# Layer statistics of the last batches moved across two stage boundaries, and the first batch prepared ahead of the blanks

**Trace summary.** One profiled execution on the slowest core, in us unless ns is written; L12 is line 12 of the kernel. 1 busy time (PEld: TensorE's weight loads), 2 busy tenths in 40 slices (PEclk: granted clock), 3 DMA queues, 4 the chain that ended last, 5 costly groups with the idle time before them and its releaser, 6 DMA issues. The chain is left out here.

```text
span 4916.3 us, 106442 instructions
## 1 busy us (share of the span) xinstructions
PE 4586.0 (93%) x42579; PEld 2033.3 (41%) x42579; DVE 3655.1 (74%) x6356; ACT 3150.1 (64%) x3450; POOL 2325.2 (47%) x2279
## 2 busy tenths in 40 slices
PE   5999969999999999999999979999999999999965
PEld 3433423333333333333333334444444444444433
DVE  4677756666666666666666678888888888888878
ACT  2444426666666666666666638888888888888844
POOL 3455553333333323233333346666666666666656
PEclk9999979999999999999999979999999999999966
DMA  4212100000000000000000000000000000000001
GB/s 102 69 52 69 35 1 1 1 1 1 1 1 1 1 1 1 1 1 1 1 1 1 1 1 2 2 2 2 2 2 2 2 2 2 2 3 2 2 7 28
DMA packets 43624, 51.44 MB, mean 10 GB/s; under 512 B 33416, under 2 KB 33544, under 8 KB 43144
## 3 DMA queue, kind: packets, MB, share of 16 engines
q1 hardware_dynamic: 40440, 44.03, 3.4%
q10 hardware_dynamic: 2704, 0.72, 0.1%
HBM read 39.73 MB, written 4.19 MB: 9 GB/s over the span
## 5 line engine op out<-in xcount | busy, mean ns | idle before, releaser
L1716 DVE TENSOR_REDUCE a_mp<-psum 128x1 f32<-128x512 f32 x2072 | 1324.8, 685 | 667.8 <-PE psum L1593 654.1
L2442 DVE TENSOR_REDUCE f_mp<-psum 128x1 f32<-128x512 f32 (+2 forms) x2352 | 1472.7, 684 | 187.1 <-PE psum L2264 171.0
L1561 ACT ACTIVATE a_prob<-psum,escale 128x1024 f32<-128x1024 f32 x1024 | 1086.3, 1110 | 524.6 <-PE psum L1642 524.6
L2224 ACT ACTIVATE f_prob<-psum,escale_f 128x1024 f32<-128x1024 f32 x1152 | 1247.2, 1112 | 217.1 <-PE psum L2341 108.4
L1650 PE MATMUL psum<-a_prob,a_v 128*64 128x512 f32 x4104 | 994.2, 605 | 0.0
L2078 POOL TENSOR_SCALAR f_hi<-f_raw,part 128x512 f16<-128x512 f32 x324 | 506.2, 1562 | 393.8 <-ACT f_raw L2182 387.5
L2264 PE MATMUL psum<-f_kf,f_qf 64*128 64x512 f16 (+2 forms) x3658 | 652.6, 307 | 40.1 <-DVE f_mp L2442 31.2
L1481 POOL TENSOR_TENSOR a_u<-a_og,a_inv 128x512 f32<-128x512 f32 x129 | 134.4, 1042 | 1167.4 <-DVE a_inv L1731 1167.4
L2354 PE MATMUL psum<-f_prob,f_vh 128*32 128x512 f32 (+3 forms) x6144 | 614.7, 495 | 9.3 <-DVE f_oc L2464 7.3
L2333 PE MATMUL psum<-f_qf,f_kf 64*128 64x512 f16 (+3 forms) x3074 | 505.5, 327 | 18.9 <-ACT f_og L2187 18.2
L1650 PEld LDWEIGHTS psum<-a_prob,a_v 128*64 128x64 f32 x4104 | 249.0, 136 | 505.1 <-issue 501.5
(11 more groups left out here) (448 smaller groups left out, 6942.4 us busy)
## 6 DMA issues: line engine op xcount, KB each, us to landing
idx<-in_itok_BS_dram SPq DMA_DIRECT2D x36, 512.0 KB, 6.0
idx<-in_itok_BS_dram SPq DMA_DIRECT2D x54, 256.0 KB, 6.9
idx<-in_x_dram SPq DMA_DIRECT2D x18, 256.0 KB, 3.6
a_qh<-a_rowT SPq DMA_DIRECT2D x258, 1.0 KB
out_dram<-h SPq DMA_DIRECT2D x16, 256.0 KB, 2.6
f_qf<-f_rowT SPq DMA_DIRECT2D x130, 4.0 KB, 1.7
wd<-in_L_ffn_Wd_dram SPq DMA_DIRECT2D x2, 256.0 KB
bd<-in_L_ffn_bd_dram ACTq DMA_DIRECT2D x16, 2.0 KB
```

The costliest lines, as they stand in the source:

```text
L1561: act.activation(prob[:, part], k.psum[:, pair:pair + 2].rearrange("p b n -> p (b n)"), ACT.Exp, scale=k.escale[:]).then_inc(s.read, 1)
L1716: dve.tensor_reduce(mp[:, tg % 2, t + 4 * r, c:c + 1], bank_of(j + r), X, ALU.max)\
L2224: act.activation(prob[:, u % NPF], k.psum[:, pair:pair + 2], ACT.Exp, scale=k.escale_f[:])\
L2442: dve.tensor_reduce(side[:, at[0]:at[-1] + 1:step], bank_of(j + r)[:, 0:len(at) * width].rearrange("p (a b) -> p a b", b=width), X, ALU.ma ...
```

**Old kernel.**

| | us |
|---|---|
| median of 3 runs | 4917.46 |
| lowest and highest of them | 4916.64, 4920.51 |
| profiled execution, its own time | 4918.01 |
| profiled execution, its span | 4916.3 |

**Reference program.**

```python
def _layernorm(x, axis=-1, eps=1e-05):
    m = jnp.mean(x, axis=axis, keepdims=True)
    v = jnp.var(x, axis=axis, keepdims=True)
    return (x - m) / jnp.sqrt(v + eps)
...
def reference(...):       # x: tokens of 16 batches x 1024, C = 64
    ...
    h = _L0_tok_ref(x, ...)                                   # embeddings, ternary linear, layer norm
    h = h + _L0_attn_ref(_layernorm(h, axis=-1), ...)         # linear attention, 8 heads
    h = h + _L0_ffn_ref(_layernorm(h, axis=-1), ...)          # 8 experts, each token takes one
    h = h + _L1_attn_ref(_layernorm(h, axis=-1), ...)         # softmax attention, 8 heads of 64
    h = h + _L1_ffn_ref(_layernorm(h, axis=-1), ...)          # causal attention per group, gates, small layers
    return h
```

**Change tried.** In `layer0` the moments of the last two batches are left out, and root and reciprocal cover the first 14 batches. The next stage takes these moments on VectorE at its beginning, with `cen` as their scratch tile, and root and reciprocal of these two batches after them. On GpSimd of that stage the preparation of the first batch and its splits stand ahead of the blanks, and TensorE waits for the blanks (`s.clear`) only before its first scores. At the end of `attention1` the root for all batches stands ahead of ScalarE's last copy; the statistics of the last batch are taken in `feedforward1`, on VectorE behind the split of the first tokens, their root on ScalarE behind the starting stream, their reciprocal behind the starting maxima. No arithmetic is added or removed but that the root and reciprocal for `layer0` come in two pieces each.

```diff
--- before.py
+++ after.py
@@ -702,6 +702,7 @@
         s.d = k.sem("l0_d")
         s.clear = k.sem("l0_clear")
         E = {name: k.sem("l0_" + name) for name in L_EVENTS}
+        k.moment, k.moment_at, k.var4, k.sd4 = E["wsel"], PAIRS_, E["var4"], E["sd4"]
 
         def first(pair):
             return isinstance(pair, int) and pair == 0
@@ -877,8 +878,9 @@
                         slot(n, i + 1, i)
                 for n in range(L_SLOTS):
                     slot(n, None, PAIRS_ - 1)
-                done("var4", NB)
-                act.activation(k.rstd[:, 0:NB * T], k.rstd[:, 0:NB * T], ACT.Sqrt, bias=k.eps_ln[:], scale=1.0 / C)\
+                early = slice(0, (NB - 2) * T)
+                done("var4", NB - 2)
+                act.activation(k.rstd[:, early], k.rstd[:, early], ACT.Sqrt, bias=k.eps_ln[:], scale=1.0 / C)\
                    .then_inc(E["sd4"], 1)
 
             @block.tensor
@@ -1232,7 +1234,7 @@
                             scaled(front, j, 2, xn3[:, j]).then_inc(E["xn3"], 1)
                     if front is not None and n == 9:
                         compare(front + 1, 1)
-                    if back is not None and n == 9:
+                    if front is not None and back is not None and n == 9:
                         for j in range(2):
                             moments(link, back, j)
 
@@ -1253,7 +1255,7 @@
                 for n in range(L_SLOTS):
                     slot(link, n, None, PAIRS_ - 1)
                 done("sd4", 1)
-                dve.reciprocal(k.rstd[:, 0:NB * T], k.rstd[:, 0:NB * T])
+                dve.reciprocal(k.rstd[:, 0:(NB - 2) * T], k.rstd[:, 0:(NB - 2) * T])
 
 
 A_BANKS = (4, 5, 7)
@@ -1352,7 +1354,7 @@
         rowT = sb("a1_rowT", [T, 2, P], FP16)
         cen = sb("a1_cen", [P, T, C], F32)
 
-        s = Parts()
+        s = k.late = Parts()
         s.clear = k.sem("a1_clear")
         s.p = k.sem("a1_p")
         s.prep = k.sem("a1_prep")
@@ -1491,19 +1493,19 @@
                     passed(pool, k.seen, s.cen, n + 1)
                     pool.tensor_tensor(cen[:], cen[:], cen[:], ALU.mult).then_inc(s.squared, 1)
 
+                pool.sem_inc(s.summed, 1)
+                pool.sem_inc(s.scaled, 2)
+                prepare_batch(0, 0, 0)
+                split_x(0, 0, 1)
+                split_q(0, 0, 2)
+                split_q(1, 1, 3)
                 pool.memset(k.h[:, 0:T], 0.0).then_inc(s.clear, 1)
                 pool.memset(k.h[:, (NB + 1) * T:], 0.0).then_inc(s.clear, 1)
                 pool.memset(k.mean[:, NB * T:], 0.0).then_inc(s.clear, 1)
                 pool.memset(k.rstd[:, NB * T:], 0.0).then_inc(s.clear, 1)
                 pool.memset(prob[:, 6:8], 0.0).then_inc(s.clear, 1)
                 pool.memset(v[:, 1], 0.0).then_inc(s.clear, 1)
-                pool.sem_inc(s.summed, 1)
-                pool.sem_inc(s.scaled, 2)
                 pool.wait_ge(s.clear, 6)
-                prepare_batch(0, 0, 0)
-                split_x(0, 0, 1)
-                split_q(0, 0, 2)
-                split_q(1, 1, 3)
                 for i in range(NB // 2):
                     for x in range(AROUND):
                         G = i * AROUND + x
@@ -1544,6 +1546,9 @@
                     act.wait_ge(s.pv, NAV * G + NAV)
                     act.activation(un[:], ps[A_SUM], ACT.Copy).then_inc(s.copied, 1)
 
+                late = slice((NB - 2) * T, NB * T)
+                act.wait_ge(k.var4, NB)
+                act.activation(k.rstd[:, late], k.rstd[:, late], ACT.Sqrt, bias=k.eps_ln[:], scale=1.0 / C).then_inc(k.sd4, 1)
                 for n, (kind, of, part) in enumerate(A_START_STREAM):
                     act.wait_ge(s.made, n + 1)
                     read_out(0, -1, kind, of + 1, 2 * (n % 2))
@@ -1562,13 +1567,12 @@
                                            ACT.Exp, scale=k.escale[:]).then_inc(s.read, 1)
                             if part == A_COPY_AT:
                                 copy_out(G)
+                act.wait_ge(s.var, NB)
+                act.activation(k.rstd_f[:, 0:NB * T], k.rstd_f[:, 0:NB * T], ACT.Sqrt, bias=k.eps_ln[:], scale=1.0 / C)\
+                   .then_inc(s.root, 1)
                 copy_out(NB * HEADS)
                 act.wait_ge(s.made, SS + SR * (NB // 2) + 2)
                 read_out(NB // 2, 0, "out", -1, 2 * ((SS + 1) % 2))
-                for n, at in ((NB, slice(0, NB * T)), (NB + 1, slice(NB * T, (NB + 1) * T))):
-                    act.wait_ge(s.var, n)
-                    act.activation(k.rstd_f[:, at], k.rstd_f[:, at], ACT.Sqrt, bias=k.eps_ln[:], scale=1.0 / C)\
-                       .then_inc(s.root, 1)
 
             @block.tensor
             def _(pe):
@@ -1657,13 +1661,13 @@
                                      rhs=k.ones[:, 0:1].to_broadcast([P, HALF]), start=True, stop=True,
                                      skip_group_check=True)
                 last.then_inc(s.pv, NAV - sum(at >= T for at in A_VALUES_AT))
-                pe.wait_ge(s.clear, 6)
                 for n, (kind, of, part) in enumerate(A_START_STREAM):
                     if n > 1:
                         pe.wait_ge(s.read, n - 1)
                     make(0, -1, kind, of + 1, part, 2 * (n % 2))
                 for j, kind, of, part in START:
                     task(0, -1, j, kind, of + 1, part, (0, 1), "start")
+                pe.wait_ge(s.clear, 6)
                 pe.wait_ge(s.row_in, 96)
                 pe.wait_ge(s.read, SS - 1)
                 make(0, 0, "exp", 0, 0, 2 * (SS % 2))
@@ -1743,6 +1747,24 @@
                     dve.wait_ge(s.squared, n + 1)
                     dve.tensor_reduce(k.rstd_f[:, ds(n * T, T)], cen[:], X, ALU.add).then_inc(s.var, 1)
 
+                def moments(b, n):
+
+                    here, mean = k.h[:, (b + 1) * T:(b + 2) * T], k.mean[:, b * T:(b + 1) * T]
+                    dve.tensor_reduce(mean, here, X, ALU.add).then_inc(k.moment, 1)
+                    dve.wait_ge(k.moment, n + 1)
+                    dve.tensor_scalar(mean, mean, 1.0 / C, None, ALU.mult).then_inc(k.moment, 1)
+                    dve.wait_ge(k.moment, n + 2)
+                    dve.tensor_tensor(cen[:], here, wide(mean, C), ALU.subtract).then_inc(k.moment, 1)
+                    dve.wait_ge(k.moment, n + 3)
+                    dve.tensor_tensor(cen[:], cen[:], cen[:], ALU.mult).then_inc(k.moment, 1)
+                    dve.wait_ge(k.moment, n + 4)
+                    dve.tensor_reduce(k.rstd[:, b * T:(b + 1) * T], cen[:], X, ALU.add).then_inc(k.var4, 1)
+
+                late = slice((NB - 2) * T, NB * T)
+                for side in range(2):
+                    moments(NB - 2 + side, k.moment_at + 4 * side)
+                dve.wait_ge(k.sd4, 2)
+                dve.reciprocal(k.rstd[:, late], k.rstd[:, late])
                 dve.sem_inc(s.maxima, 2)
                 dve.sem_inc(s.row_done, 1)
                 for j, kind, of, part in START:
@@ -1762,16 +1784,6 @@
                 dve.wait_ge(s.root, 1)
                 dve.reciprocal(k.rstd_f[:, early], k.rstd_f[:, early])
                 inverses(1, NB * HEADS, SS + SR * (NB // 2) + 1)
-                means(NB, NB * HEADS + 2)
-                here = k.h[:, NB * T:(NB + 1) * T]
-                late = slice(NB * T, (NB + 1) * T)
-                dve.wait_ge(s.mean, NB + 1)
-                dve.tensor_tensor(cen[:], here, wide(k.mean_f[:, late], C), ALU.subtract).then_inc(s.cen, 1)
-                dve.wait_ge(s.cen, NB + 1)
-                dve.tensor_tensor(cen[:], cen[:], cen[:], ALU.mult).then_inc(s.squared, 1)
-                variances(NB)
-                dve.wait_ge(s.root, 2)
-                dve.reciprocal(k.rstd_f[:, late], k.rstd_f[:, late])
 
 
 F_BANKS = (4, 5, 7)
@@ -2202,6 +2214,9 @@
                     if n == 1:
                         act.wait_ge(s.clear, 4)
                     read_out(0, -1, kind, of + 1, part, 2 * (n % 2))
+                act.wait_ge(k.late.var, NB + 1)
+                act.activation(k.rstd_f[:, NB * T:(NB + 1) * T], k.rstd_f[:, NB * T:(NB + 1) * T], ACT.Sqrt, bias=k.eps_ln[:],
+                               scale=1.0 / C).then_inc(k.late.root, 1)
                 for a in range(2):
                     act.wait_ge(res.turned, a + 1)
                     act.activation(res.xT[:, a], k.psum[:, 2 * a:2 * a + 2].rearrange("p b n -> p (b n)"), ACT.Copy).then_inc(res.copied, 1)
@@ -2505,6 +2520,23 @@
                         dve.tensor_tensor(to[:, half * HALF:(half + 1) * HALF], raw[:, (r // 2) % 2, half], hi[:, r % 2],
                                           ALU.subtract).then_inc(s.laid, 1)
 
+                late, last = k.late, slice(NB * T, (NB + 1) * T)
+                latest = pr[:, 0:T].rearrange("p t l d -> p t (l d)")
+
+                def late_statistics():
+
+                    mean = k.mean_f[:, last]
+                    dve.wait_ge(late.summed, NB * HEADS + 2)
+                    dve.tensor_reduce(mean, k.h[:, last], X, ALU.add).then_inc(late.mean_sum, 1)
```

(12 more changed lines are left out.)

**Effect.** The kernel needs nearly the same time, 0.32% less.

| | before | changed |
|---|---|---|
| median of 7 runs, us | 4917.46 | 4901.33 |
| lowest to highest | 4913.44 to 4920.51 | 4897.53 to 4904.98 |
| span of the profiled execution | 4916.3 | 4901.8 |

The ratio is 0.9968, with a 95% interval from 0.9958 to 0.9978: 16.1 us or 0.33% faster, and by the interval between 10.8 and 20.7 us.

What follows compares the result with a forecast made beforehand. Long stages fill TensorE and VectorE, so only the serial chains at handovers were to shrink: 7.3 us at the first plus 6.0 at the second, 13.3 in sum, giving 4904 us, range 4898 to 4911.

Steps and rivals of the forecast that it cites:

- Statistics out of the end of the first layer: First handover: with last statistics, root and reciprocal moved, the next stage begins at about 673.2 instead of 677.69, 4.5 us sooner.
- Blanks behind the preparation: First handover: six blanks, 677.69 to 681.46, fall into GpSimd idle time behind the first batch, another 3.8 us.
- collisions: First handover: VectorE's 6.3 us of statistics beside GpSimd's preparation; one product took 1.80 instead of 1.04, so 1.0 us off.
- Net of this handover: First handover, layer end to attention start: the gains less the slowdown beside VectorE, net 7.3 us.
- Root ahead of ScalarE's last copy of the attention: Second handover: the root fits into ScalarE's 3.46 us wait, so the output's reciprocal no longer waits: 2.6 us.
- Last batch's statistics into the next stage: Second handover: next stage begins 0.3 us behind GpSimd, 3.6 us more; VectorE's 6.35 us gap holds their 3.3 us.
- the last reciprocal: Second handover: the last reciprocal loses 0.2 us, leaving that handover net 6.0 us.
- The strongest way to slower: Long loops: changed timing shifts granted clock or waits; 0.5% would give 4930 us; chance of slower 0.03.

**Why the prediction was right.**

The prediction was 4904 us, 13.3 us less, with a range from 4898 to 4911. Measured were 4901.33, 16.1 us less.

**The main cause.** The changed kernel is faster because its stages wait less where one hands over to the next. Stages hand over through a serial chain in which TensorE does nothing, and the change takes links out of both chains. In the traces, the first (the last product of the first layer on VectorE to the first transposes of the attention) went from 19.71 to 12.16 us, the second (ScalarE's last copy of the attention to the first operation of the next stage) from 11.94 to 5.80. With only the first changed the kernel was 9.5 us faster (4.4 to 13.3), with only the second 7.3 (2.5 to 11.3), with both 16.1 (10.8 to 20.7): each part helps by itself, and they add up within these intervals.

**Statistics out of the end of the first layer: 4.5 us expected.** The interval from GpSimd's last write of tokens to the start of the attention went from 4.83 to 0.36 us, 4.47 less. A term was missed: the way from the first layer's last product to that write became 0.83 us shorter. GpSimd's last sums no longer run beside VectorE's statistics, and the two operations below give 0.67 of it. Of before, then of the changed kernel:

```profile
668.39 0.68 POOL L747 TENSOR_TENSOR h<-l_ys,l_xt 128x128 f32<-128x128 f32 x1 [0.18 <-POOL l_ys L743]
669.04 1.71 POOL L739 TENSOR_TENSOR l_yw<-l_yw 128x512 f32<-128x512 f32 x1
```

```profile
667.25 0.46 POOL L748 TENSOR_TENSOR h<-l_ys,l_xt 128x128 f32<-128x128 f32 x1 [0.18 <-POOL l_ys L744]
667.66 1.26 POOL L740 TENSOR_TENSOR l_yw<-l_yw 128x512 f32<-128x512 f32 x1
```

**Blanks behind the preparation: 3.8 us expected, 1.0 lost to collisions.** The blanks left 3.6 us. The collisions between VectorE's moved statistics and GpSimd's preparation cost 1.43 us, half more than expected: the estimate went by one slowed product (1.80 instead of 1.04 us, rounded up to 1.0), and two operations and a copy met VectorE (1.48, 1.70 and 1.16 us where they take 1.04, 1.26 and 0.61 alone). VectorE needed 7.4 us for these statistics, where 6.3 were expected. With them left out at the attention's start the preparation took 4.53 us instead of 5.96. With the blanks put back in front of the preparation the transposes started 3.1 us later; that is shown for the stretch alone, since the one execution of that kernel took 4900.39 us, no more than the changed kernel. Net of this handover 7.55 us where 7.3 were expected: the missed term and the undersized one nearly cancel, and that they do is luck.

The traces show who slows whom. VectorE's product of two inputs in SBUF took 1.41 us instead of 0.69 when GpSimd's was under way, GpSimd's took 1.48 instead of 1.04 when VectorE's had begun first, and VectorE's sums (TENSOR_REDUCE) kept their 0.69. The Trainium skill, "SBUF — State Buffer", section "Who interferes with whom", describes this: a VectorE instruction with two SBUF inputs and a GpSimd instruction that reads SBUF exclude each other, whoever starts first goes on, and a reduce never contends; beside a GpSimd operation that only writes, such a two-input instruction goes on too. By this rule, the trace agrees: 1.48 and 1.70 us against 1.04 and 1.26, 1.41 against 0.69, and no loss in the reduces; its last part no run here shows. With the blanks in front the preparation began 3.74 us after the attention's start, as before the change (3.73), so GpSimd's blanks lost nothing; but no product of VectorE ran beside them. A multiplication of VectorE with one input (TENSOR_SCALAR, 128x8) did meet them, and took 2.96 us instead of 0.17, until the last blank had ended. So the blanks in front did not let the statistics pass ahead of the preparation; they held them up too, and only 0.5 of the 1.43 us of collisions went.

**Root ahead of ScalarE's last copy of the attention: 2.6 us expected.** The reciprocal of the outputs started 2.62 us after they were in SBUF, now 0.04. Alone, this edit shortened the second handover from 11.94 to 9.42 us, 2.52 net; ScalarE's wait of 3.46 us held load and root, and 1.74 us of it was left.

**Last batch's statistics into the next stage: 3.6 us expected, 0.2 lost.** GpSimd's last write to the first operation went from 3.93 to 0.31 us, 3.62 less. In VectorE's gap of 6.35 us in the feed-forward stage the statistics took 3.9 us instead of the expected 3.3, slowed by GpSimd, and the gap held them. The 0.2 us were forecast for the last reciprocal; it ran at 2903.6, and no loss can be told apart there. The 0.20 us that were measured lie elsewhere, between the stage's start and its first maxima: GpSimd's products there had been slowed by the statistics, and one of them now ran into VectorE's second split of the keys. Of before, then of the changed kernel:

```profile
2872.23 0.47 DVE L2501 TENSOR_SCALAR f_hi<-f_raw,part 128x512 f16<-128x512 f32 x1
```

```profile
2857.01 1.27 POOL L2144 TENSOR_TENSOR f_prob<-f_prob,rstd_f 128x512 f32<-128x512 f32 x1 [0.18 <-POOL f_prob L2142]
...
2857.30 1.26 DVE L2516 TENSOR_SCALAR f_hi<-f_raw,part 128x512 f16<-128x512 f32 x1
```

That split ended 19.03 us after the start of the stage before and 19.24 after the change. So this term has the right size for a reason that wasn't forecast.

**What is above 13.5 us.** The interval holds the sum of the handovers (10.8 to 20.7 us for the whole change), so the remaining 2.6 us needn't be more than scatter. Two pieces of it are seen. The first layer's last product started at 665.1 on average in four kernels with the changed end of that layer and at 666.1 in four traces with the old one, although no work had been left out up to there. That average microsecond is made of a setup that took 149.8 to 152.5 us in the changed four and 152.1 to 152.8 in the old four, and of falls of TensorE's granted clock, of which one, worth 1.3 us, stands in all of the old four and in none of the changed four. Why is open. And the last two stages vary: from the feed-forward stage's first maxima to the end the traces have 2034.4 to 2040.7 us, with no order by kernel; the two traces of the kernel before have 2038.5 and 2039.2. The strongest way to slower, long loops that lose half a per cent to the clock or to waits, didn't happen: the attention's loop took 2122.57 us before and 2122.45 after.

**What to carry to other kernels.**

Where stages follow one another with a barrier, look at the timeline of each handover, from the last instruction of the busiest engine in one to its first in the next: 32 us of chain in 4900 don't show in shares of busy time, only as two lower digits of TensorE in the slices of the page, and 13.5 of them could go without touching a loop. Work that only a later stage needs, and blanks that only a later instruction reads, belong behind the first link of the next chain; an operation on old data belongs into a wait ahead of the last link. Small terms of this kind are proven by the length of the stretch in the trace, which repeats to some hundredths of a microsecond, while totals scatter by several. What such a stretch gives can be lost or doubled behind it, so the total needs many runs.

**What the runs showed of the hardware.**

The granted clock rises after the start of a stage at a moment that isn't fixed by the instructions: the changed kernel and the one with only the first handover changed have the same ones up to the attention's end. TensorE was busy for all of the 3.50 us in the first row of each table, ahead of or around the rise. Two stretches of the first scores, busy us and number of instructions of PE, PEld, DVE, ACT and POOL, then the granted clock of TensorE (0.50 is 1.2 GHz, 1.00 is 2.4 GHz), DMA share and GB/s; of the kernel before, of the changed one, and of the one with only the first handover changed:

```profile
711.50:715.00 3.50, 3.50 (x16) 1.46 (x15) 2.01 (x4) 1.27 (x1) 0.00 (x0) 0.50 0.02 5
715.00:719.50 4.50, 4.50 (x28) 1.42 (x26) 2.28 (x4) 3.55 (x6) 0.48 (x1) 0.85 0.00 0
```

```profile
703.00:706.50 3.50, 3.50 (x16) 1.47 (x15) 2.00 (x4) 1.28 (x1) 0.00 (x0) 0.50 0.02 5
706.50:711.00 4.50, 4.50 (x24) 1.41 (x24) 1.87 (x3) 3.21 (x5) 0.08 (x1) 0.76 0.00 0
```

```profile
702.70:706.20 3.50, 3.50 (x18) 1.49 (x17) 2.13 (x5) 1.25 (x1) 0.00 (x0) 0.56 0.02 5
706.20:710.70 4.50, 4.50 (x31) 1.47 (x32) 2.47 (x4) 4.28 (x7) 1.03 (x2) 1.00 0.00 0
```

The work from the attention's first exponential to its third took 4.13, 4.56 and 3.31 us in these three, with the same instructions. The four traces with the old start of the attention agree, at 4.12 to 4.15 us; the four with the new one have 3.31, 3.45, 3.95 and 4.56. So right behind the handover between 0.8 us was won and 0.4 lost, and the change lost 0.43 us here.

The clock also falls within the first layer, at another place in the same instructions. The same view of before, then of the changed kernel:

```profile
560.00:565.00 5.00, 3.62 (x11) 1.33 (x10) 4.83 (x10) 0.50 (x2) 0.00 (x0) 0.77 0.00 0
```

```profile
560.00:565.00 5.00, 4.42 (x20) 1.39 (x17) 3.57 (x11) 3.06 (x5) 0.00 (x0) 1.00 0.00 0
...
625.00:630.00 5.00, 3.57 (x8) 1.27 (x9) 4.10 (x13) 0.59 (x2) 1.46 (x2) 0.67 0.01 2
```

The fall of the kernel before costs it 1.3 us (28.39 us instead of 27.06 between two products of VectorE). It followed two idle stretches of TensorE, of 0.96 and 0.42 us; the kernel with only the first handover changed has the same two and kept its full clock.

A blank of GpSimd can hold VectorE: with the six blanks ahead of the preparation, a TENSOR_SCALAR of 128x8 took 2.96 us instead of 0.17, while a TENSOR_REDUCE of 128x512 beside the first blanks kept its 0.69.
